# Second edge loop of a graph network: destination ids spread by a bf16 matmul of ones, and the second radial layer ahead of the segment sums on PE

## What was changed

The destination ids are split in the preparation into two bf16 parts, `dst & -128` and `dst & 127`, and stored to DRAM as two rows. In the second edge loop a group loads these two rows of 512 (2 KB) in place of the broadcast. PE multiplies them by a 2x128 matrix of ones, which puts hi + lo into all 128 partitions of PSUM bank 7, and VectorE compares from there. That matmul waits until the comparison of the group before has read the bank. On PE the second radial layer now stands ahead of the sums of the group three back.

```diff
# preparation
+        dst_parts = dram("dst_parts", (2, EP), BF16)
+        ones2 = sb("ones2", [2, P], BF16)
+            part_i = [sb(f"dst_part_i{i}", [P, SB, P], I32, ph) for i in range(2)]
+            part_b = [sb(f"dst_part_b{i}", [P, SB, P], BF16, ph) for i in range(2)]
...
-                    hold(sp, made, 6)
+                    hold(sp, made, 8)
+                    for i in range(2):
+                        sp.dma_start(dst_parts[i].rearrange("(b t e) -> t b e", t=P, e=P), part_b[i][:, :, :])\
+                            .then_inc(dma_w, 16)
...
-                    hold(sp, dma_w, 128 + 16 * (H + 3))
+                    hold(sp, dma_w, 128 + 16 * (H + 5))
...
+                    for i, bits in enumerate((-P, P - 1)):
+                        ch.link(dve.tensor_scalar(part_i[i][:, :, :], dsts[:, :, 1:P + 1], bits, None, ALU.bitwise_and))
+                    ch.wait()
+                    for i in range(2):
+                        dve.tensor_copy(part_b[i][:, :, :], part_i[i][:, :, :]).then_inc(made, 1)
+                    ch.link(dve.memset(ones2[:, :], 1.0))
# second edge loop
-        drow = [sb(f"drow{i}", [P, 512], I32) for i in range(4)]
+        drow = [sb(f"drow{i}", [2, 512], BF16) for i in range(4)]
...
-        drow_v = ins["dst_flat"].rearrange("(g n) -> g n", n=512)
+        drow_v = dst_parts.rearrange("s (g n) -> g s n", n=512)
# SP
-                        hold(sp, eq_made, n - 3)
+                        hold(sp, drow_mm, n - 3)
...
-                        sp.dma_start(drow[s][:, :], drow_v[at].broadcast_to([P, 512])).then_inc(big_in[s], 16)
+                        sp.dma_start(drow[s][:, :], drow_v[at].squeeze(0)).then_inc(big_in[s], 16)
# VectorE
-                        dve.wait_ge(big_in[s], m.loads(64))
+                        dve.wait_ge(drow_mm, m.n + 1)
                         need(dve, summed, 4 * (m.n - 3))
-                        dve.tensor_tensor(eq[s][:, :, :], drow[s][:, :].rearrange("p (t e) -> p t e", t=TG),
+                        dve.tensor_tensor(eq[s][:, :, :], banks[7][:, :].rearrange("p (t e) -> p t e", t=TG),
                                           rep(idx[s][:, 4:8], 2, P), ALU.is_equal).then_inc(eq_made, 1)
# TensorE
                         pe.matmul(banks[0][0:S, :], rbf_w[:, 352:416], xs[g.slot][:, :], start=True, stop=True)\
                             .then_inc(hid_mm, 1)
-                    if tail:
-                        t = g.back(3)
-                        pe.wait_ge(mids, t.n + 1)
-                        pe.wait_ge(scaled, t.n + 1)
-                        pe.wait_ge(eq_made, t.n + 1)
-                        for j in range(TG):
-                            need(pe, row_out, 4 * t.n - 3 + j)
-                            pe.matmul(banks[3 + j][:, 0:AGG1], eq[t.slot][:, j, :], mid_[t.slot][:, j, :],
-                                      start=True, stop=True).then_inc(summed, 1)
+                        need(pe, eq_made, n)
+                        pe.matmul(banks[7][:, :], ones2[:, :], drow[g.slot][:, :], start=True, stop=True)\
+                            .then_inc(drow_mm, 1)
                     if mid:
                         m = g.back(1)
                         pe.wait_ge(hid_made, m.n + 1)
...
                             if j % 2:
                                 mm.then_inc(weights, 1)
+                    if tail:
+                        t = g.back(3)
+                        pe.wait_ge(mids, t.n + 1)
+                        pe.wait_ge(scaled, t.n + 1)
+                        pe.wait_ge(eq_made, t.n + 1)
+                        for j in range(TG):
+                            need(pe, row_out, 4 * t.n - 3 + j)
+                            pe.matmul(banks[3 + j][:, 0:AGG1], eq[t.slot][:, j, :], mid_[t.slot][:, j, :],
+                                      start=True, stop=True).then_inc(summed, 1)
```

More of the change, by code:

```diff
@@ L611, in build @@
                     has_row, has_carry, node_a, NK)
-        edge_loop_1(nc, ctx, sem, banks, wt, rbf_w, ins, rbf_parts, conv_table, agg1, NG)
+        edge_loop_1(nc, ctx, sem, banks, wt, rbf_w, ones2, ins, rbf_parts, dst_parts, conv_table, agg1, NG)
         carry_add(nc, ctx, sem, banks, ident, ins, agg1, fix_idx, NT, chain)
@@ L1512, in _, with edge_loop_1 @@
                 batches(pe, NB, step)
-def edge_loop_1(nc, ctx, sem, banks, wt, rbf_w, ins, rbf_parts, conv_table, agg1, NG):
+def edge_loop_1(nc, ctx, sem, banks, wt, rbf_w, ones2, ins, rbf_parts, dst_parts, conv_table, agg1, NG):
     with ExitStack() as ph:
@@ L1538, in edge_loop_1 @@
         out_done = [sem(f"l1_out_done{i}") for i in range(2)]
-        (hid_mm, tanhed, hid_made, weights, mids, eq_made, summed, row_out, u_made, scaled) = (
-            sem("l1_" + n) for n in ("hid_mm", "tanhed", "hid_made", "weights", "mids", "eq_made", "summed",
+        (drow_mm, hid_mm, tanhed, hid_made, weights, mids, eq_made, summed, row_out, u_made, scaled) = (
+            sem("l1_" + n) for n in ("drow_mm", "hid_mm", "tanhed", "hid_made", "weights", "mids", "eq_made", "summed",
                                      "row_out", "u_made", "scaled"))
```

## What the kernel has to compute

```python
h = silu(edge_scalars @ (Wfc1 / sqrt(16)))      # (E, 64)  "hidden layer"
w = h @ (Wfc2 / sqrt(64))                       # (E, 192) "second radial layer", weights w0..w3
e0, e1 = f0[edge_src], f1[edge_src]             # gathered rows of conv_table
mid0 = w0 * e0 * sh0
mid1 = w3 * einsum('eum,em->eu', e1, sh1) / sqrt(3)
mid2 = w1[:, :, None] * e0[:, :, None] * sh1[:, None, :]
mid3 = w2[:, :, None] * e1 * sh0[:, :, None]
# each of them: segment_sum over edge_dst, divided by the count
```

## Baseline

| | |
|---|---|
| median of 3 runs | 9512.57 us (9503.9 to 9516.63) |
| the profiled execution | 9546.32 us, span 9544.5 us |
| busy, whole span | PE 81%, DVE 84%, ACT 65%, POOL 67% |
| second edge loop, 7300 to 7600 us: busy | PE 263.8, DVE 247.0, ACT 166.7, POOL 215.0 us of 300 |
| there: DMA busy share, rate, granted PE clock | 0.79, 254 GB/s, 0.90 |
| there, ScalarE, mean of one | tanh L1644 591 ns; sum to SBUF L1652 483 ns; scaling L1661 336 ns (four in a row start about 0.24 us apart) |
| there, VectorE, mean of one | comparison L1603 685 ns; hidden layer L1610 672 ns (the next one starts about 0.60 us after it) |
| destination ids `m_drow` | 416 loads of 256 KB |

### Profiler output for the unedited kernel

The page is one execution under the profiler, slowest core; times in us unless marked ns, Lnnn a source line. Parts: engine busy times, 40 slices in busy tenths (PEclk is TensorE's granted clock), DMA queues, the critical chain, the costliest instruction groups (busy, mean ns, idle before and its releaser), DMA issues. The chain is left out here.

```text
span 9544.5 us, 209517 instructions
## 1 busy us (share of the span) xinstructions
PE 7741.5 (81%) x44836; PEld 6099.8 (64%) x45251; DVE 8045.5 (84%) x20383; ACT 6239.5 (65%) x18922; POOL 6378.6 (67%) x5685
## 2 busy tenths in 40 slices
PE   0838888888888888888888888498888888888845
PEld 0528888788788787887787787244555555555534
DVE  3559999999999999999999999455888888887844
ACT  2428888888888888888888888222555555555521
POOL 0477777777777777777777776432777777776756
PEclk9999999999999999999999999555889888988977
DMA  5324444444444444444444443211787777887753
GB/s 185 110 73 113 111 110 112 110 110 112 109 112 111 110 112 111 110 112 110 111 111 109 112 112 98 90 48 53 252 256 253 254 255 256 256 254 248 256 142 95
DMA packets 1028439, 1374.42 MB, mean 144 GB/s; under 512 B 258787, under 2 KB 714726, under 8 KB 1026342
## 3 DMA queue, kind: packets, MB, share of 16 engines
q0 software_dynamic: 268480, 460.88, 20.3%
q1 hardware_dynamic: 416998, 440.07, 15.7%
q10 hardware_dynamic: 342912, 472.92, 13.7%
HBM read 843.20 MB, written 529.96 MB: 144 GB/s over the span
## 5 line engine op out<-in xcount | busy, mean ns | idle before, releaser
L702 POOL DMA_INDIRECT feat<-src_table,e_pack x1664 | 2071.7, 1245 | 902.5 <-issue 458.1
L1578 POOL DMA_INDIRECT m_gs<-conv_table,m_pack x1664 | 1799.1, 1081 | 837.7 <-issue 594.4
L702 POOL DMA_INDIRECT feat_d<-dst_table,e_pack x1664 | 1835.2, 1103 | 507.1 <-issue 504.3
L1689 PE MATMUL bank<-m_mid,m_eq 128*128 128x384 f32 x3328 | 1401.5, 572 | 0.0
L1689 PEld LDWEIGHTS bank<-m_mid,m_eq 128*128 128x128 f32 x3328 | 696.9, 220 | 537.2 <-issue 283.4
L1028 PE MATMUL bank<-ident,stg 128*128 128x128 f32 (+1 forms) x4992 | 744.9, 308 | 279.6 <-DVE stg L742 279.6
L921 ACT ACTIVATE st<-bank 128x512 f32<-128x512 f32 (+1 forms) x1248 | 670.6, 592 | 439.7 <-PE bank L1028 346.5
L950 PE MATMUL bank<-ha,eq 128*128 128x164 f32 x3328 | 617.7, 332 | 347.7 <-issue 345.2
L1661 ACT ACTIVATE m_mid<-m_u,m_pack 128x64 f32<-128x64 f32 x1664 | 442.5, 336 | 698.2 <-DVE m_u L1619 654.9
L1652 ACT ACTIVATE m_orow<-bank 128x384 f32<-128x384 f32 x1664 | 716.8, 483 | 276.2 <-PE bank L1689 269.8
L1028 PEld LDWEIGHTS bank<-ident,stg 128*128 128x128 f32 (+1 forms) x4992 | 634.1, 154 | 383.5 <-DVE stg L742 379.6
(11 more groups left out here) (303 smaller groups left out, 21020.4 us busy)
## 6 DMA issues: line engine op xcount, KB each, us to landing
agg<-m_orow ACTq DMA_DIRECT2D x832, 384.0 KB
agg<-orow ACTq DMA_DIRECT2D x416, 336.0 KB
e_drow<-in_dst_flat SPq DMA_DIRECT2D x416, 256.0 KB
m_drow<-in_dst_flat SPq DMA_DIRECT2D x416, 256.0 KB
e_xs<-rbf_parts SPq DMA_DIRECT2D x832, 48.0 KB
m_xs<-rbf_parts SPq DMA_DIRECT2D x832, 48.0 KB
feat<-src_table,e_pack POOLq DMA_INDIRECT x1664
feat_d<-dst_table,e_pack POOLq DMA_INDIRECT x1664
```

The costliest lines, as they stand in the source:

```text
L702: pool.indirect_dma_start(out=out[:, j, 0:D], out_offset=None, in_=table, in_offset=bass.IndirectOffsetOnAxis(ap=idx[s][:, col + j:col + j ...
L1578: pool.indirect_dma_start(out=gs[s][:, j, :], out_offset=None, in_=conv_table, in_offset=bass.IndirectOffsetOnAxis(ap=idx[s][:, j:j + 1], ...
L1689: pe.matmul(banks[3 + j][:, 0:AGG1], eq[t.slot][:, j, :], mid_[t.slot][:, j, :], start=True, stop=True).then_inc(summed, 1)
```

## A guess before measuring

The prediction took a cycle over two groups, 12.23 us or 6.12 a group, to bound the second edge loop: (6.12 - 6.02) x 416 = +42 us, preparation +10, together about +52. It predicted 9560 us, range 9390 to 9670.

## On the chip

Run time went up by 5.3%.

The changed kernel takes 10027.34 us median (10021.17 to 10029.17), the kernel before 9514.6 us in the runs beside it: ratio 1.0533, 95% interval 1.0517 to 1.0548, slower by 5.3%. The profiled execution spans 10019.4 us, against 9544.5 us.

The account below looks back on a forecast made before the run.

Parts of the forecast that it names:

- a cycle over two groups: Second edge loop: comparison, spreading, weights, sums, evictions, scalings, tanh, hidden layer take 12.23 us, 6.12 a group.
- the gain: Second edge loop: dropping the broadcast load removes nearly all load stalls, alone 0.97 us x 416, about 400 us.
- PE's terms: Second edge loop, TensorE: weights 1.56 us and sums 2.85 us, put into the cycle of 12.23 us.
- loads were what the kernel before lost time to: Second edge loop: 6.02 us a group against 5.03 undisturbed; the remainder is waiting for loads.
- the comparison from PSUM costs the same: Second edge loop, VectorE: comparing from PSUM takes the same 0.68 us.
- the preparation costs 10 us: Preparation: four passes over 1,664 columns about 6 us, two more small stores some 4 us: +10.
- the order of weights and sums: Second edge loop, PE: sums only after weights, so ScalarE's evictions, scalings and next tanh come late; 6.12 us a group.

## Review

### Why the forecast had the direction and missed the size

The forecast was 9560 us, between 9390 and 9670, with 48% on slower. It came to 10027 us, +513 us in place of +52.

**The main cause.** The spreading matmul waits for VectorE's comparison of the group before, and stands on PE ahead of the weights that VectorE needs next. PE stands still 1.6 to 2.6 us, mostly 2.2 to 2.6, in every second group. After most of these waits its clock is granted at 1.2 instead of 2.4 GHz for about 3.5 us or more, and the weights and sums in that stretch lie in the cycle that sets the pace. Two measurements give the same price. In the changed kernel's own trace, 71 rounds of two groups took 14.23 us in the mean, of which 1.94 us is what weights and sums took beyond their time at full clock: 0.97 us a group, some 400 us in all. And giving PE five more matmuls a group ahead of the wait brought the clock to 1.00 and the time from 10027 to 9625 us, 402 us less, with more work to do. Moving the spreading matmul behind the weights, so that they no longer wait for the comparison, gave 9402 us: the step from 9625 to 9402 us is the tie itself, with whatever the added matmuls cost. The page "TensorE: Matmul & The Clock Gate" of the Trainium skill (section "HAM oscillation — how this bites in real kernels") tells of a like pattern in a matmul loop that waits for its loads: the wait slows the clock, the next piece of work starts at the low one, and this comes back in every round. The trace shows it with a wait for another engine, and after shorter waits than the 3 to 5 us of the page's example: 0.50 after a wait of 2.24 us, lengthened weights and sums in 62 of the 71 rounds, and 0.86 in the mean over the loop.

**That a cycle over two groups gives the gain back: right, and its size at full clock nearly so.** The forecast added it up to 12.23 us for two groups. The 71 rounds took 12.12 to 12.48 us without the clock's part, 12.30 in the mean; nine of them had weights and sums at full clock, and took 12.46 or 12.47 us. With the clock as granted a group took 7.09 us. The kernel with the five added matmuls took 6.13 us a group, but that it equals half of 12.23 is luck: there PE's own work alone takes 6.00 us.

**That PE's terms could be taken from rows at full clock: wrong, and this is the step that failed.** The forecast put the weights at 1.56 us and the sums at 2.85 us, both read in groups where the clock was 1.00, and compared the result with an average of 6.02 us that held clock losses. In one round of the changed kernel's trace, from 7306.28 to 7320.38 us, the terms are: comparison's end to the weights 0.37, weights 1.98, sums and last eviction 4.53, scalings and hand-over to tanh 1.39, tanh and hand-over 0.71, hidden layer 0.61, to the next group's start 3.03, to the comparison's end 1.48. That is 14.10 us against 12.23. Of the 1.87 us more, 0.42 are the weights and 1.20 the sums with their eviction; all other terms together are 0.25 longer. The forecast had the numbers to see it: a pace of 6.12 us and about 4.9 us of PE work a group (hidden layer 0.33, spreading 0.33, weights 1.50, sums 2.78, each from its start to the next one's) leave PE idle over a microsecond a group. And in the kernel before, after PE had stood 2.68 us for a load, the sums took 4.47 instead of 2.85 us.

**That loads were what the kernel before lost time to: the waits went as forecast, but they were not worth what the forecast gave them.** The wait for the broadcast, 130.7 us in 1000, is 0.0 after the change, and the DMA share fell from 0.79 to 0.56. The forecast valued this at about 400 us (0.97 us a group; its own 6.02 less 5.03 is 0.99). But with the broadcast kept and the weights put ahead of the sums, the wait fell to 22.8 us and the kernel took 9423 us; with the broadcast gone as well and the spreading matmul behind the weights it took 9402. In that order the broadcast costs about 20 us. What its removal is worth in the old order, with nothing tied to the comparison, no run shows.

**That the comparison from PSUM costs the same: right**, 682 against 685 ns. **That the preparation costs 10 us: right**, the second edge loop starts 9.1 us later, and the four passes took 5.6 us of it.

**That the order of weights and sums is what gives the gain back by making ScalarE late: only half of it.** In the kernel before, with the broadcast kept, that order alone made it 1.2% faster (9423 us). With the ids from PE and the old order the kernel took 11317 us. So the new order by itself costs nothing; the loss comes from the wait that stands in front of the weights.

**What stays open.** With the spreading matmul behind the weights the terms added up at full clock had given 5.4 us a group, and 5.65 were measured. The clock there is 0.96, which may be part of it; that was not isolated. The wait has moved from the gathers (96 us in 1000 with the broadcast and the new order, 6 without the broadcast and untied) to tanh (32 to 101 us), which leaves the 20 us between 9423 us (runs of 9418 to 9433) and 9402 us (9399 to 9411). Nor is it shown why 9 of the 71 rounds kept the full clock after waits of 2.1 to 2.2 us.

### What to carry over

When work moves onto an engine that serves others in program order, ask what its semaphore waits for and what stands behind it in the queue: here the same matmul one place later was worth 6%. Add up the new cycle, then ask how long TensorE stands still in it; if the waits are as long as those after which the clock of the kernel before fell, take TensorE's terms from rows at the low clock. An average measured under stalls already holds such losses, and must not be set against a sum at full clock. And before a sum is called confirmed by a run, check that nothing else in that run gives the same number.

### What was not expected of the hardware

Between 7300 and 7420 us of the changed kernel, eight waits of 2.2 to 2.6 us on TensorE were each followed by about 3.5 or 7 us at 1.2 GHz; from 7008 to 8019 us the weights and sums took longer than at full clock behind 62 of 71 waits, the shortest of them 1.63 us. In half-microsecond windows from 7300 to 7600 us the clock was under 0.8 for 60.0 us in the kernel before, 87.5 us in the changed one, 24.5 us with the spreading matmul behind the weights, and 0 with the repeated matmuls. Useless work on the engine that seemed to be in the way made the kernel 4% faster than it was without.
